# ScalarE takes the FFN's gate first in each piece, and the clip of c is folded into the products

**Profile.** How to read it: one execution, slowest core, us unless ns; L and a number is a source line. 1 busy time by engine, 2 the same in 40 slices (tenths; PEclk the granted TensorE clock), 3 DMA queues, 4 the chain that set the end, 5 groups by cost and what they waited for, 6 DMA issues and landing times.

```text
span 1066.5 us, 11892 instructions; the slowest of 8 cores (1056.6 to 1066.5 us)
## 1 busy us (share of the span) xinstructions
PE 830.6 (78%) x3974; PEld 386.6 (36%) x3974; DVE 691.5 (65%) x1174; ACT 649.2 (61%) x829; POOL 95.0 (9%) x118
## 2 busy tenths in 40 slices
PE   2465669999688588768899999989999996467770
PEld 1432224443244233323354444435444442333220
DVE  5658669635565467776732589884238889539994
ACT  5778859756397475565477455457744455545651
POOL 0045200101100000100200001110000111000000
PEclk9999889999799899988999999999999999559785
DMA  8992189596766254776600044462003445202222
GB/s 256 343 339 87 60 247 324 165 303 224 204 218 210 94 143 98 150 122 122 109 20 1 1 30 44 48 64 54 1 1 19 43 59 60 30 1 12 28 21 20
DMA packets 31611, 116.61 MB, mean 109 GB/s; under 512 B 4352, under 2 KB 4608, under 8 KB 30272
## 3 DMA queue, kind: packets, MB, share of 16 engines
q1 hardware_dynamic: 21536, 88.58, 26.3%
q0 software_dynamic: 10016, 27.27, 20.2%
HBM read 98.01 MB, written 17.83 MB: 109 GB/s over the span
## 4 chain that ended last, share of the span: by engine, by line
PE 35%; issue 24%; ACT 15%; DVE 14%; DMA 8%; SPq 2%; POOL 1%; DVEq 0%; ACTq 0%; POOLq 0%
PE ps L362 15%; PE ps L398 12%; DMA stage<-l1p 4%; PE ps L460 3%; DMA stage<-w2p 3%; DMA w1f<-w1p 2%; ACT hq L896 2%; ACT stage L890 2%; ACT L917 2%; DVE l_c L675 1%; DVE l_c L710 1%; ACT absdump L825 1%; DVE l1q L640 1%; PE ps L372 1%; DVE l_ha L701 1%
## 5 line engine op out<-in xcount | busy, mean ns | idle before, releaser
L398 PE MATMUL ps<-xslot,l1q 128*128 128x512 bf16 x1024 | 252.2, 410 | 37.3 <-ACT l_gt L1024 18.6
L362 PE MATMUL ps<-xslot,w1q 128*128 128x512 bf16 x1024 | 244.8, 395 | 16.2 <-DVE w1q L635 8.4
L398 PEld LDWEIGHTS ps<-xslot,l1q 128*128 128x128 fp8e4 x1024 | 104.3, 104 | 180.3 <-issue 81.4
L372 PE MATMUL ps<-hq,w2q 128*128 128x512 bf16 x768 | 169.7, 379 | 0.0
L362 PEld LDWEIGHTS ps<-xslot,w1q 128*128 128x128 fp8e4 x1024 | 100.3, 101 | 138.3 <-issue 44.2
L896 ACT ACTIVATE hq<-ps,vp 128x512 bf16<-128x512 f32 x128 | 87.5, 693 | 75.8 <-PE ps L362 75.5
L372 PEld LDWEIGHTS ps<-hq,w2q 128*128 128x128 fp8e4 x768 | 75.2, 98 | 90.6
L1015 ACT ACTIVATE l_al<-l_al 128x512 f32<-128x512 f32 x32 | 20.2, 630 | 121.8 <-DVE l_al L682 121.8
L644 DVE TENSOR_REDUCE absc<-stage 128x1 f32<-128x1024 f32 x56 | 67.6, 1212 | 39.5 <-DMA stage<-l1p 29.3
L890 ACT ACTIVATE stage<-stage,scl 128x1024 int32<-128x1024 f32 x64 | 71.1, 1141 | 30.2 <-DMA stage<-w2p 17.7
L1058 POOL DMA_DIRECT2D outT<-l_c x32 | 28.2, 881 | 628.2 <-DVE l_c L714 628.2
(11 more groups left out here) (170 smaller groups left out, 1271.2 us busy)
## 6 DMA issues: line engine op xcount, KB each, us to landing
stage<-l1p SPq DMA_DIRECT2D x61, 512.0 KB, 5.0
stage<-w2p SPq DMA_DIRECT2D x58, 512.0 KB, 6.5
w1f<-w1p SPq DMA_DIRECT2D x8, 2048.0 KB, 40.0
outT<-l_c POOLq DMA_DIRECT2D x33, 256.0 KB, 6.8
xtile<-x SPq DMA_DIRECT2D x16, 512.0 KB, 14.4
xring<-xT POOLq DMA_DIRECT2D x27, 256.0 KB, 4.4
outT<-xring POOLq DMA_DIRECT2D x27, 256.0 KB, 6.1
xnspill<-xslot POOLq DMA_DIRECT2D x1, 1024.0 KB, 6.1
```

Of the source, the lines that this page charges most:

```text
L362: m = e.matmul(bank(b), w1q[p][:, c * 128:(c + 1) * 128], X[g][:, c, :], start=(c == 0), stop=(c == DC - 1))
L372: m = e.matmul(bank(b), w2q[j][:, c * 128:(c + 1) * 128], hq[j][:], start=(j == 0), stop=(j == J - 1))
L398: m = e.matmul(bank(w), l1q[4 * c + w][:, d * 128:(d + 1) * 128], src[:, d, :], start=(d == 0), stop=(d == DC - 1))
```

**Old kernel.**

| what | value |
|---|---|
| time, median of 3 runs | 1070.54 us (1065.59 to 1120.19) |
| time of the profiled execution | 1068.05 us |
| its span, slowest core | 1066.5 us (cores 1056.6 to 1066.5) |
| PE busy | 830.6 us (78%) |
| DVE busy | 691.5 us (65%) |
| ACT busy | 649.2 us (61%) |
| chain that ended last | PE 35%, issue 24%, ACT 15%, DVE 14%, DMA 8% |

**Computes.**

```
# layer 0
xn = layernorm(x)
s = linear recurrence over xn (64 states), projected back to 1024
g = silu( gelu(xn @ tern(W1).T + b1) @ tern(W2).T + b2 )     # FFN, 4096 wide: "the FFN's gate"
x = x + s * g
# layer 1, on xn = layernorm(x); q8 is xn rounded to 8 bits by token
dt  = clip(softplus(q8 @ tern(W_dt) + b_dt), 0.001, 1)
b_t = clip(q8 @ tern(W_x)[:D] + b_x[:D], -5, 5)
c_t = clip(q8 @ tern(W_x)[D:] + b_x[D:], -5, 5)
alpha = exp(clip(dt * A, -10, 0))
h = prefix * cumsum(dt * b_t / prefix_shift)     # prefix = cumprod(alpha) along the tokens
y = h * tanh(c_t), with NaN and infinities put to 0
x = x + y * silu(xn @ tern(weight).T)            # layer 1's own gate
```

**Change tried.** ScalarE takes silu of the FFN's output of chunk s - 1 as the first operation of piece s, ahead of Exp, and not behind the second Exp. VectorE's operation that adds the bias to c and clips it at 5 from above (L676) is gone: tanh adds the bias itself and is taken of the unclipped c. The two sides of the clip, now at tanh(5) = T5 and -T5, go into the two products that were there: the upper side into the product with the mask `ha`, the lower side into the product with `h`, in this order (before, the lower side with `h` came first and the plain product with the mask second).

```
@@ l1_evac (VectorE)
                 e.scalar_tensor_tensor(cb[:], bank(2), wscl["x"], rrow[:], Alu.mult, Alu.mult)._wait_ge(s_l1, 4 * k + 3).then_inc(s_ct, 1)
-                e.tensor_scalar(cb[:], cb[:], bx[:, 8 + c:9 + c], 5.0, Alu.add, Alu.min)._wait_ge(s_ct, k + 1).then_inc(s_cc, 1)
                 e.tensor_scalar(L["z"][:], L["z"][:], E_LO, E_HI, Alu.max, Alu.min)._wait_ge(s_ez, k + 1).then_inc(s_E, 1)
@@ l1_tail (VectorE)
-                m2 = dv(e.scalar_tensor_tensor(cb[:], cb[:], -T5, L["h"][:], Alu.max, Alu.mult)._wait_ge(s_tanh, k + 1))
-                e.wait_ge(s_c, m2)
-                m2 = dv(e.tensor_mul(cb[:], cb[:], L["ha"][:]))
+
+                e.wait_ge(s_c, m)
+                m2 = dv(e.scalar_tensor_tensor(cb[:], cb[:], T5, L["ha"][:], Alu.min, Alu.mult)._wait_ge(s_tanh, k + 1))
                 if g < G - 1:
                     e.tensor_copy(mcar[:, c:c + 1], L["ha"][:, GW - 1:GW])
+                e.wait_ge(s_h, k + 1)
+                m2 = dv(e.scalar_tensor_tensor(cb[:], cb[:], -T5, L["h"][:], Alu.max, Alu.mult)._wait_ge(s_c, m2))
                 e.wait_ge(s_c, m2)
                 e.tensor_mul(cb[:], cb[:], L["gt"][:])._wait_ge(s_gate, k + 1).then_inc(s_y, 1)
@@ the pieces (ScalarE)
                     k = (g - 1) * DC + s
+                    if g < G and s >= 1:
+                        silu(g, s - 1, 4 + (s - 1) % 2)
                     e.activation(L["z"][:], L["z"][:], Act.Exp, bias=bdt[:, s:s + 1])._wait_ge(s_z, k + 1).then_inc(s_ez, 1)
...
-                    if g < G and s >= 1:
-                        silu(g, s - 1, 4 + (s - 1) % 2)
-                    e.activation(cbuf[k % 2][:], cbuf[k % 2][:], Act.Tanh)._wait_ge(s_cc, k + 1).then_inc(s_tanh, 1)
+                    e.activation(cbuf[k % 2][:], cbuf[k % 2][:], Act.Tanh, bias=bx[:, 8 + s:9 + s])._wait_ge(s_ct, k + 1).then_inc(s_tanh, 1)
                     if k:
                         e.wait_ge(s_y, k)
                     e.activation(L["gt"][:], bank(3), Act.Silu, scale=wscl["f"])._wait_ge(s_l1, 4 * k + 4).then_inc(s_gate, 1)
```

More of the change, by code:

```diff
@@ L180, in build_core @@
         s_z, s_bt, s_ct, s_E, s_dA = sem("z_out"), sem("b_out"), sem("c_out"), sem("e_held"), sem("dta")
-        s_cc = sem("c_min")
         s_ez, s_ln, s_alp, s_tanh, s_gate = sem("exp_z"), sem("dt_made"), sem("alpha"), sem("tanh_c"), sem("gate")
```

**After the run.** Run time went down by 1.5%.

The kernel after takes 1051.89 us (1049.53 to 1056.54, 4 runs) against 1070.12 us; the ratio is 0.985, 95% interval 0.981 to 0.990, so it is faster by 1.5%, within 2%. The times are medians of all runs and the ratios are of the runs in the chip's faster state alone, as one of the four runs before (1120.19 us) and one of the four of each experiment (1086 to 1138 us) were in a slower one. The profiled execution took 1049.53 us, its span is 1048.0 us on the slowest core.

The account below looks back on a forecast made before the run. Bounds: a ring through silu in g = 2 and 3, ternary weights in g = 1, VectorE in the last stage. Gains of 9, 3, 2 and 2 us sum to 16 from profiled 1068: 1053 us, 8 in 10 between 1046 and 1062.

Parts of the forecast that it names:

- Silu alone opens the ring, 0.75 us a piece, 9 us: In g = 2 and 3, silu first lets PE set pace: 0.75 us for six pieces per stage, 9 us.
- One load less stands ahead of silu: On ScalarE, silu taken first finds the gate's table still loaded; the other load moves to tanh, the count stays.
- The end of each stage keeps about 1 us, 3 us: ScalarE's chain to the last silu loses one silu and one clip, about 1 us in each of three stages.
- In g = 1 freeing silu gains little: PE then waits for the ternary weights; only the dropped clip helps, 0.2 to 0.4 us in seven pieces, 2 us.
- The last stage, 2 us: Bound by VectorE; the dropped clip gives 0.40 us, about 0.15 goes back: 2 us in eight pieces.
- The first product of the tail waits for the mask's scan: VectorE, last stage: the first product waits for the scan to drain, taking back about 0.15 us.
- The other side: the first Exp starts later behind silu: Recurrence starts 0.7 us later in 24 pieces, no gain elsewhere: 1086 us; slower by over 2% given 0.03.

**Why the prediction was right, and where its terms were off.**

The forecast was 1053 us, 1046 to 1062, within 2%; the time is 1051.89 us, 1070.12 before. (In the stages g = 1 to 3 layer 1 runs beside the FFN's second product, in the last stage alone; a piece is one of the eight chunks of a stage.) The main cause of the 1.5% is the one that was named: in the stages g = 2 and 3 each piece had a ring over three engines (evacuation of c, VectorE's tail of the piece before, the second Exp, a table load, silu, the product with the states, layer 1's products, c again) that took 14.91 us, while PE's own work takes 14.24 us. With silu first in the piece the ring is open and PE sets the pace; the two stages went from 121.4 and 121.1 to 116.8 us, 8.9 of the 15.7 us that the stages add up to below.

- *Silu alone opens the ring, 0.75 us a piece, 9 us.* The mechanism holds: with silu moved and VectorE untouched the pieces were at 14.24 us and the two stages lost 4.2 and 3.8 us, 8.0 together. The size was a little high: a piece gained 0.67 us, as PE's turn is 14.24 us and not the 14.1 assumed, and the forecast's own figures, 14.91 less 14.1, make 0.81 where it used 0.75. What was not seen is that the dropped clip alone would have given nearly as much: with the clip of c moved and silu left in place the ring was 14.41 us and the stages lost 3.8 and 3.5 us. The two parts shorten the same wait, and once one has taken it the other is worth 0.5 to 0.8 us a stage.
- *One load less stands ahead of silu.* True, but not the reason for the gain: with silu put behind the first Exp, which takes two loads of 1.28 us more in each piece, the stages still took 116.8 us. Whether the load alone, taken out of the closed ring (14.91 less 1.28 us is under PE's 14.24), would have opened it was not tried.
- *The end of each stage keeps about 1 us, 3 us.* This term was mis-sized. The step that fails is that ScalarE's chain to the last silu shrinks by a silu and a clip. Against the kernel with only silu moved, the whole change gains 0.5 us a stage (117.3 to 116.8) in g = 2 and 3, which is the clip's share; silu's share does not arrive. From the second Exp of the last piece to the last silu nothing became shorter, 5.42 us from start to start before and 5.42 after. Before, at the end of g = 2:

```profile
705.24 0.63 ACT L1015 ACTIVATE l_al<-l_al 128x512 f32<-128x512 f32 x1 [4.05 <-DVE l_al L682]
...
710.66 0.67 ACT L917 ACTIVATE sgate<-ps,vp 128x512 f32<-128x512 f32 x1
```

  And after:

```profile
695.11 0.63 ACT L1017 ACTIVATE l_al<-l_al 128x512 f32<-128x512 f32 x1 [4.08 <-DVE l_al L680]
...
697.64 1.28 DVE L690 TENSOR_TENSOR_SCAN l_h<-l_al,carry,l_v 128x512 f32<-128x512 f32 x1
697.68 0.67 ACT L1024 ACTIVATE l_gt<-ps,scl 128x512 f32<-128x512 f32 x1
...
698.96 0.63 ACT L1025 ACTIVATE l_ha<-l_h 128x512 f32<-128x512 f32 x1 [0.61 <-DVE l_h L690]
...
700.53 0.67 ACT L917 ACTIVATE sgate<-ps,vp 128x512 f32<-128x512 f32 x1
```

  ScalarE reaches the absolute value of h 0.61 us early and waits for VectorE's scan of h; before, a silu of 0.69 us stood in that time.
- *In g = 1 freeing silu gains little.* Right, as far as cores that differ by up to 4.6 us in this stage show it: with only silu moved it took 159.7 us, 158.9 before, and with only the clip moved 156.2; the stage lost 2.3 us with both, where 2 for the clip and 1 at the end were forecast. PE's waits in a piece, 4.00 us for silu and then 0.97 for the ternary weights, became one of 4.37 us for the ternary weights, which VectorE makes last in the piece.
- *The last stage, 2 us.* It lost 3.1 us. VectorE's turn, from one evacuation of z to the next, went from 11.79 to 11.51 us, 0.28 in place of 0.25, which is 1.7 us in six turns. The rest is the first turn, 11.0 us before and 9.52 after. There PE sets the pace, and its granted clock rose earlier from the lower of its two levels, 0.50 (1.2 GHz), to 1.00 (2.4 GHz). The evacuations of z and c in the first piece, before and then after:

```profile
952.88 0.75 DVE L670 SCALAR_TENSOR_TENSOR l_z<-ps,scl,rhorow 128x512 f32<-128x512 f32 x1 [9.34 <-PE ps L398]
...
957.28 0.75 DVE L675 SCALAR_TENSOR_TENSOR l_c<-ps,scl,rhorow 128x512 f32<-128x512 f32 x1 [0.45 <-PE ps L398]
```

```profile
939.51 0.75 DVE L669 SCALAR_TENSOR_TENSOR l_z<-ps,scl,rhorow 128x512 f32<-128x512 f32 x1 [9.14 <-PE ps L397]
...
942.96 0.75 DVE L674 SCALAR_TENSOR_TENSOR l_c<-ps,scl,rhorow 128x512 f32<-128x512 f32 x1 [0.45 <-PE ps L397]
```

  And windows of the slowest core (PE, PEld, DVE, ACT, POOL busy with counts, then the granted clock, DMA share, GB/s), before and after:

```profile
949.20:953.00 3.80, 3.73 (x9) 1.35 (x10) 0.12 (x1) 0.00 (x0) 0.00 (x0) 0.50 0.00 0
953.00:958.00 5.00, 5.00 (x21) 2.13 (x20) 2.58 (x4) 0.72 (x1) 0.00 (x0) 0.84 0.01 2
```

```profile
935.90:939.50 3.60, 3.56 (x9) 1.29 (x10) 0.00 (x0) 0.00 (x0) 0.00 (x0) 0.53 0.00 0
939.50:944.00 4.50, 4.50 (x22) 2.05 (x21) 3.03 (x5) 0.72 (x1) 0.00 (x0) 1.00 0.01 2
```

  From z's evacuation to c's it was 4.40 us before and 3.45 us after. With only silu moved, where VectorE's work in this stage is as before, the stage was 1.2 us shorter too, so about 1 us of the 3.1 is the clock, for which the forecast had no term. It is no accident of one execution: from z's evacuation to c's takes 4.27 to 4.56 us on the eight cores before and 4.10 to 4.50 with only the clip moved, but 3.45 to 3.56 on all eight cores of each of the three kernels in which silu stands earlier. By the clock's record in the same traces it had also fallen earlier: on all 16 cores with silu in its old place 0.3 to 1.2 us behind the last product with the states of g = 3, on all 24 with silu moved 0.8 to 1.9 us ahead of it, while PE waited for the last silu (3.25 to 3.78 us there, 3.08 to 3.12 with silu in its old place). So the earlier rise came with silu's place in the stages before; why it follows from it is not shown.
- *The first product of the tail waits for the mask's scan.* Seen. VectorE's tail before, then after, in the last stage:

```profile
1016.66 1.28 DVE L703 TENSOR_TENSOR_SCAN l_ha<-l_al,carry,l_ha 128x512 f32<-128x512 f32 x1
1017.86 0.67 DVE L708 SCALAR_TENSOR_TENSOR l_c<-l_c,l_h 128x512 f32<-128x512 f32 x1
```

```profile
998.80 1.28 DVE L701 TENSOR_TENSOR_SCAN l_ha<-l_al,carry,l_ha 128x512 f32<-128x512 f32 x1
1000.20 0.69 DVE L708 SCALAR_TENSOR_TENSOR l_c<-l_c,l_ha 128x512 f32<-128x512 f32 x1
```

  1.40 us in place of 1.20 from the scan to the next operation: 0.20 given back of the 0.43 that the clip had taken, where 0.15 of 0.40 was forecast.
- *The other side: the first Exp starts later behind silu.* It does not reach the path. In g = 3 after, that Exp ends at 819.29 us and the operation of VectorE that needs it starts at 820.75, behind the evacuation of c.
- *Left out of the sum:* the first FFN product between the stages, 69.7 us before on every core, takes 68.0 to 71.0 us after. Its median fell by 1.4 us ahead of g = 2 and stayed ahead of g = 3.

Added up by stage medians: 2.3 in g = 1, 4.6 and 4.3 in g = 2 and 3, 3.1 in the last stage and 1.4 in the first FFN product, 15.7 us against the 16 of the forecast. The measured medians are 18.2 us apart; most of the rest, 2.6 us, lies ahead of the stage g = 1 (358.5 to 355.9 us), where nothing was changed. That the total came out closer than its terms is partly luck: too much at the ends of the stages, nothing for PE's clock and for the first FFN product; and 1068 less 16 is 1052, not the 1053 given.

Which wait a freed engine meets next decided most of this. One rule of the Trainium skill bears on the order of ScalarE's work: the page "ScalarE: Activation LUTs", section "Rules for kernel authors", advises to group functions by table set. The trace agrees in that silu right behind the layer's gate, the same function, needs no load (one is left for silu in the whole kernel after, 22 before), but the loads only moved to tanh, 32 in place of 11, and the time did not come from them.

**What to carry to other kernels.**

A wait that stands in every piece is worth its length only up to the next wait behind it: on the slowest core 32 us less of PE's waits for silu made the stages about 12 us shorter, since in one stage the ternary weights came last anyhow and 20 us came back as waits for them. Where a wait closes a ring over several engines, write the ring down and compare it with the next longest one, here 14.91 us against PE's own 14.24: opening it and shortening it are substitutes, here 8.0 and 7.3 us alone and 8.9 together. An in-order engine's operation whose input is long ready, and for which another engine waits, belongs ahead of those that wait for another engine.

**What the runs showed of the hardware beyond that.**

The first FFN product of 32 x 8 matmuls takes one of a few lengths from core to core of the same kernel, most often near 68.0, 69.7 or 70.8 us. After, ahead of g = 2, core 0 took 68.0 us and core 2 70.7 us. Both had the same idle of 3.14 us on PE in front of it; core 2's granted clock was then at 0.50, the lower level of 1.2 GHz, core 0's stayed at 1.00. Core 2, then core 0, in the columns of the windows above:

```profile
514.00:518.50 4.50, 4.50 (x11) 1.53 (x12) 4.36 (x10) 1.40 (x2) 1.76 (x3) 0.50 0.71 158
```

```profile
509.60:514.00 4.40, 4.32 (x20) 1.97 (x21) 4.26 (x9) 2.69 (x4) 1.88 (x3) 1.00 0.66 186
```

In nearly the same length of time the one ran 11 matmul records and the other 20. What decides between the two was not tried.

A table load cost its own 1.28 us and nothing beside: with silu put behind the first Exp, silu starts 1.30 us after its load does (640.52 to 641.82). Nor is there a gap ahead of a load: with only the clip moved, the second Exp ends at 654.89 us, the load starts at 654.90 and silu at 656.20. The Trainium skill's page "ScalarE: Activation LUTs", section "What ACT_TABLE_LOAD costs", gives 1283 ns for the load and about 1380 ns of drain with every switch to a different set. The trace bears out the load; the drain is not seen here.
